# Attention of a graph network: the numbers of the near rows as 16-bit integers, fetched two groups ahead into a buffer of their own

### What does this kernel compute?

```python
def reference(x, src, dst, edge_weight1, ...):
    h = relu(layernorm(x))
    x = x + attention(h, Wq, bq, Wk, bk, Wv, bv, src, dst)     # the stage that changes
    h = relu(layernorm(x))
    x = x + hyperbolic_messages(h, edge_weight1, edges=(src, dst), ...)
    return x

def attention(x, ..., src, dst):
    q, k, v = x @ Wq + bq, x @ Wk + bk, x @ Wv + bv            # reshaped to (n, 8, 32)
    scores = einsum('ehd,ehd->eh', q[src], k[dst]) / sqrt(32)
    m = segment_max(scores, dst)
    e = exp(scores - m[dst])
    z = segment_sum(e, dst)
    return segment_sum(v[src] * (e / z[dst])[:, :, None], dst).reshape(n, 256)
```

### Which lines change?

The first sort casts its row numbers to int16 too and stores them in a new array `numbers`, beside the float32 marks, which the ends of the penalties still need. The attention broadcasts from `numbers` (256 KB a group) into a tile `near_no` of two places, issued two groups ahead of the rest of SyncE's work for a group; it waits for the Abs of the group two before. Abs reads `near_no` and writes `hotT`, and ScalarE now waits itself until the matmuls have read the columns of two groups before.

```diff
--- before.py
+++ after.py
@@ -411,7 +411,6 @@
              "lines_out", "lk_out"))
         self.got_in = ctx.gather_sem(m, f"{tag}_got_in")
         if weighed:
-            self.near_no = sb("near_no", [P, SC, SPAN, P], I16)
             self.wv, self.w_copied, self.w_moved, self.w_turned = (sem(n) for n in ("dve_w", "w_copied", "w_moved", "w_turned"))
         else:
             self.edge, self.pens = sb("edge", [P, 2, SC], F32), sb("pens", [P, SC, SPAN, PEN], F32)
@@ -451,6 +450,7 @@
         part_i = sb("part_i", [P, 2, SC, SPAN, P], I32)
         spread = part_i.rearrange("p n j i e -> p (n j i e)")[:, 0:RT * P].bitcast(F32).rearrange("p (j e) -> p j e", e=P)
         part = sb("part", [P, 2, SC, SPAN, P], F32)
+        near_no = sb("near_no", [P, SC, SPAN, P], I16)
         scol_dst = sb("scol", [P, SC * P * SPAN * 2], I32)
         scol_src = guest.x.rearrange("p n b d -> p (n b d)")[:, 0:SC * P * SPAN * 3].bitcast(I32)
         pk, pw = pb("pk", [P, 2, 512]), pb("pw", [P, 2, 512])
@@ -516,7 +516,9 @@
                              part[:, 0].rearrange("s j i e -> s j (i e)")).then_inc(D.lk_out, 16)
                 sp.dma_start(D.e.marks[0:1, P - 1:P], m.minus[0:1, 0:1]).then_inc(D.lk_out, 16)
                 sp.dma_start(D.e.marks[0:1, P + N:P + N + 1], m.minus[0:1, 0:1]).then_inc(D.lk_out, 16)
-                sp.wait_ge(D.lk_out, 48)
+                sp.dma_start(D.e.numbers.rearrange("o (j s x) -> s (o j) x", s=P, x=SPAN * P),
+                             near_no.rearrange("s j i e -> s j (i e)")).then_inc(D.lk_out, 16)
+                sp.wait_ge(D.lk_out, 64)
                 for n, first in enumerate((P - 1, P + SPAN * P)):
                     ends = D.e.marks[0:1, first:first + N].rearrange("o (j s x) -> s (o j) x", s=P, x=SPAN * P)
                     sp.dma_start(D.edge[:, n, :], ends[:, :, 0], allow_slow_non_contiguous=True).then_inc(D.edge_in, 16)
@@ -535,7 +537,7 @@
                 store_offsets(S)
                 sp.wait_ge(S.cut, 1)
                 sp.dma_start(S.e.lk.rearrange("o (j s x) -> s (o j) x", s=P, x=SPAN * P),
-                             S.near_no.rearrange("s j i e -> s j (i e)")).then_inc(S.lk_out, 16)
+                             near_no.rearrange("s j i e -> s j (i e)")).then_inc(S.lk_out, 16)
                 for j in range(SC):
                     sp.dma_start(S.e.w[0:1, j * SPAN * P * P:(j + 1) * SPAN * P * P].rearrange("o (s i n) -> s (o i) n", i=SPAN, n=P),
                                  got_of(S)[:, j, :, 1, :].bitcast(F32)).then_inc(S.lines_out, 16)
@@ -693,7 +695,7 @@
                     elif step == 3:
                         dve.wait_ge(o.got_in, 16 * SC)
                         if o is S:
-                            dve.wait_ge(D.lk_out, 48)
+                            dve.wait_ge(D.lk_out, 64)
                         ln.mark(V.tensor_single_scalar(part_i[:, 0], got[:, :, :, 0, :], WORD, ALU.logical_shift_right))
                         ln.mark(V.tensor_single_scalar(part_i[:, 1], got[:, :, :, 0, :], (1 << WORD) - 1, ALU.bitwise_and))
                         ln.wait(1)
@@ -702,9 +704,8 @@
                         ln.mark(V.tensor_tensor(join(part[:, 0]), join(part_i[:, 0]), lift_all, ALU.subtract))
                         ln.wait(1)
                         ln.mark(V.tensor_copy(part[:, 1], part_i[:, 1]))
-                        if o.weighed:
-                            ln.wait(1)
-                            ln.mark(V.tensor_copy(o.near_no[:, :, :, :], part[:, 0]))
+                        ln.wait(1)
+                        ln.mark(V.tensor_copy(near_no[:, :, :, :], part[:, 0]))
                         ln.wait()
                         dve.sem_inc(o.cut, 1)
                     elif step == 4:
@@ -1755,6 +1756,7 @@
         hotT = m.tab_c[:, 2 * SLOT:2 * SLOT + 2 * G * P].rearrange("p (t n) -> p t n", t=2)
         prod = m.tab_c[:, 2 * SLOT + 2 * G * P:2 * SLOT + 2 * G * P + G * DIM].rearrange("p (k d) -> p k d", d=DIM)
         COLS = BODY
+        near_no = sb("near_no", [P, 2, G * P], I16)
         col = sb("col", [P, COLS, G, 2], I32)
         hot = sb("hot", [P, 2, G, P])
         pv = sb("pv", [P, 2, G, HEADS, HD])
@@ -1809,11 +1811,16 @@
                         sp.wait_ge(weighed, 2 * t.plus(-COLS).n + 2)
                     sp.dma_start(col[:, t.h, :, :], edges.cols[:, bass.ds(t.n * G, G), :]).then_inc(col_in[t.h], 16)
 
+                def fetch_near(t):
+                    if not t.exists():
+                        return
+                    if t.plus(-2).exists():
+                        sp.wait_ge(far_cols, t.plus(-2).n + 1)
+                    sp.dma_start(near_no[:, t.h % 2, :], edges.numbers[:, bass.ds(t.n * (G * P), G * P)].to_broadcast([P, G * P])).then_inc(bc_in[t.h % 2], 16)
+
                 def fetch(t):
                     fetch_col(t.plus(2))
-                    if t.plus(-2).exists():
-                        sp.wait_ge(kx_in, t.plus(-2).n * SG + SG)
-                    sp.dma_start(hotT[:, t.h % 2, :], edges.lk[:, bass.ds(t.n * (G * P), G * P)].to_broadcast([P, G * P])).then_inc(bc_in[t.h % 2], 16)
+                    fetch_near(t.plus(2))
                     if t.h % WG == 0:
                         if t.plus(-BODY).exists():
                             sp.wait_ge(readied, t.plus(-BODY).window * 3 + 3)
@@ -1823,7 +1830,9 @@
                                      edges.pens[bass.ds(t.window * WSTEPS, WSTEPS), P + 1:P + 3].unsqueeze(0).to_broadcast([HEADS, WSTEPS, 2])).then_inc(pen_in[t.wslot], 16)
 
                 fetch_col(Turn(0, 0))
+                fetch_near(Turn(0, 0))
                 fetch_col(Turn(0, 1))
+                fetch_near(Turn(0, 1))
                 each_turn(sp, fetch, 0)
 
             @block.gpsimd
@@ -1934,7 +1943,9 @@
                     if not t.exists():
                         return
                     act.wait_ge(bc_in[t.h % 2], t.turns(2) * 16)
-                    A.activation(hotT[:, t.h % 2, :], hotT[:, t.h % 2, :], ACT.Abs, bias=m.minus_lane[:, 0:1]).then_inc(far_cols, 1)
+                    if t.plus(-2).exists():
+                        act.wait_ge(kx_in, t.plus(-2).n * SG + SG)
+                    A.activation(hotT[:, t.h % 2, :], near_no[:, t.h % 2, :], ACT.Abs, bias=m.minus_lane[:, 0:1]).then_inc(far_cols, 1)
                     act.wait_ge(far_cols, t.n + 1)
                     A.activation(hotT[:, t.h % 2, :], hotT[:, t.h % 2, :], ACT.Relu, scale=-1.0, bias=one).then_inc(hotT_in, 1)
 
@@ -2649,7 +2660,7 @@
                     e.w = dr(f"{tag}_weights", (1, steps * span * P))
                 else:
                     e.marks = dr(f"{tag}_marks", (1, P + steps * span * P + span * P))
-                    e.lk = e.marks[:, P:]
+                    e.numbers = dr(f"{tag}_near", (1, steps * span * P), I16)
                     e.pens = dr(f"{tag}_penalties", (steps * span, PEN))
             sort_both(nc, m, by_dst, by_src)
         m.low, m.tab_c = sb("low", [P, TW + TAB]), sb("tab_c", [P, TAB])
```

### What did one profiled run look like?

One profiled execution on the slowest core, in us unless ns is written; L12 is line 12 of the kernel. 1 busy time (PEld: TensorE's weight loads), 2 busy tenths in 40 slices (PEclk: granted clock), 3 DMA queues, 4 the chain that ended last, 5 costly groups with the idle time before them and its releaser, 6 DMA issues. The chain is left out here.

```text
span 3887.2 us, 62551 instructions
## 1 busy us (share of the span) xinstructions
PE 3038.1 (78%) x12662; PEld 2372.8 (61%) x12663; DVE 3414.9 (88%) x9099; ACT 2221.0 (57%) x5983; POOL 2042.6 (53%) x2409
## 2 busy tenths in 40 slices
PE   3756565378788777787847699999999999999595
PEld 2434333356566555565636578888888888888363
DVE  7899999589999989999976499999999999999576
ACT  3226554155555555555547577777767776777266
POOL 1000000277777777777710377777777777776002
PEclk8667766689999989999968899999999999999797
DMA  2111000478787878877835576666666666665611
GB/s 56 41 57 42 14 27 14 150 248 244 237 242 241 240 234 240 244 236 240 248 105 157 163 201 195 186 189 185 191 186 186 184 192 187 180 189 160 125 29 53
DMA packets 294625, 635.08 MB, mean 163 GB/s; under 512 B 77585, under 2 KB 146514, under 8 KB 294048
## 3 DMA queue, kind: packets, MB, share of 16 engines
q0 software_dynamic: 141312, 463.96, 40.5%
q1 hardware_dynamic: 152994, 168.11, 15.7%
HBM read 587.26 MB, written 44.65 MB: 163 GB/s over the span
## 5 line engine op out<-in xcount | busy, mean ns | idle before, releaser
L2276 POOL DMA_INDIRECT area<-d_xr,ms_col x880 | 891.4, 1013 | 520.5 <-DMA ms_col<-by_src_edge_cols 233.1
L1839 POOL DMA_INDIRECT low<-d_qv,at_col x528 | 558.1, 1057 | 191.3 <-issue 160.2
L2369 PE MATMUL ms_near_a<-low,ms_hotT 128*128 x1760 | 531.8, 383 | 49.0 <-issue 21.5
L2370 PE MATMUL ms_near_c<-tab_c,ms_hotT 128*128 x1760 | 525.9, 380 | 0.0
L1885 PE MATMUL at_out<-at_pv,at_hot 128*128 128x264 f32 x1760 | 521.6, 423 | 3.7 <-DVE area L2051 3.0
L1865 PE MATMUL at_kx<-area,tab_c 128*128 x1760 | 495.8, 409 | 31.3 <-ACT tab_c L1939 20.1
L1839 POOL DMA_INDIRECT tab_c<-d_qv,at_col x352 | 380.3, 1080 | 112.0 <-issue 106.0
L1865 PEld LDWEIGHTS at_kx<-area,tab_c 128*128 128x128 f32 x1760 | 352.7, 205 | 109.9 <-issue 53.0
L2369 PEld LDWEIGHTS ms_near_a<-low,ms_hotT 128*128 128x128 f32 x1760 | 328.7, 189 | 117.1 <-issue 71.2
L2389 PE MATMUL ms_out<-ms_more,ms_hot 128*128 128x257 f32 x1408 | 369.6, 386 | 22.8 <-DVE ms_hot L2503 22.4
L1885 PEld LDWEIGHTS at_out<-at_pv,at_hot 128*128 128x128 f32 x1760 | 336.2, 204 | 68.9 <-issue 11.2
(11 more groups left out here) (357 smaller groups left out, 6397.1 us busy)
## 6 DMA issues: line engine op xcount, KB each, us to landing
tab_c<-by_dst_marks SPq DMA_DIRECT2D x110, 512.0 KB, 5.4
ms_near_no<-by_src_near SPq DMA_DIRECT2D x110, 224.0 KB
area<-d_xr,ms_col POOLq DMA_INDIRECT x880
d_qv<-qkv_rows SPq DMA_DIRECT2D x10, 1120.0 KB, 5.0
low<-d_qv,at_col POOLq DMA_INDIRECT x528, 4.1
d_xr<-mid_hm SPq DMA_DIRECT2D x5, 1128.8 KB, 5.5
tab_c<-d_qv,at_col POOLq DMA_INDIRECT x352
qkv_x<-in_x_dram SPq DMA_DIRECT2D x5, 1120.0 KB
```

The source lines that it names most:

```text
L1839: pool.indirect_dma_start(out=ring[t.slot][:, k, :], out_offset=None, in_=m.d_qv, in_offset=bass.IndirectOffsetOnAxis(ap=col[:, t.h, k, 0: ...
L2276: pool.indirect_dma_start(out=far_rows(t, p)[:, k, :], out_offset=None, in_=m.d_xr, in_offset=bass.IndirectOffsetOnAxis(ap=col[:, t.h, SPA ...
L2369: TE.matmul(near_a[:, (SPAN * p + k) % 4, 0:TW], rows, m.tab_a[:, bass.ds(at, TW)], start=True, stop=True)
L2370: last = TE.matmul(near_c[:, p % 2, k * DIM:(k + 1) * DIM], rows, m.tab_c[:, bass.ds(at, DIM)], start=True, stop=p % 2 == 0)
```

### What were the times without the change?

| | before |
|---|---|
| time, median of 3 runs | 3892.61 us (3892.53 to 3893.68) |
| profiled execution: its time, span | 3888.98 us, 3887.2 us |
| attention, first to last broadcast | 742.7 to 1943.8 us |
| 850 to 1900 us: DVE busy | 987.3 us of 1050 |
| 850 to 1900 us: DMA, mean | 240 GB/s, of which 198.36 MB by gathers, 53.29 MB by other transfers |
| broadcast, issue to landing, median | 5.4 us |
| gather, issue to landing, min, median and max | 3.4, 4.1 and 6.2 us |

### What did the forecast say?

The prediction took GpSimd's gathers to pace the attention, eight making a group's 11.1 us. With 0 us for the attention and 0.8 us added to 3892.6 us, it forecast 3893.4 us, range 3880 to 3901 us.

### Did it help?

Run time stayed within half a per cent, up by 0.45%.

| | before | after |
|---|---|---|
| time, median of 10 runs | 3890.78 us (3878.64 to 3894.51) | 3907.53 us (3898.46 to 3915.77) |
| ratio, 95% interval | | 1.0045 (1.0032 to 1.0059) |
| profiled execution: its time, span | 3888.98, 3887.2 us | 3900.17, 3898.3 us |
| first gather of the attention | 744.7 us | 744.3 us |
| end of its last addition | 1997.3 us | 2008.9 us |

The change made the kernel 17 us slower. In the two traces the attention begins at the same moment and ends 11.6 us later, and the rest of the span keeps that distance. First the view of the earlier trace rows, of the changed kernel: GpSimd's groups from 850 to 1900 us, as count, busy, mean ns, idle before.

A forecast was written before the change was run, and what follows sets the result against it.

The forecast's parts named there:

- the term of 0 us for the attention: Attention: halving the broadcast and removing ScalarE's waits for it lies off the path GpSimd's gathers set, so 0 us.
- VectorE's waits without a named cause: Attention, VectorE's first product: 22 us of unnamed waits, 42 us in all, could at most shrink, for some 3870 us.
- An engine that issues without a stop gets no faster: Attention, GpSimd's gathers: rows landing earlier through less traffic would not speed up GpSimd; only 9 us waited for ring slots.
- ScalarE's waits: Attention: ScalarE's 131 us of waits for the broadcast go, but it then waits for the chain of maxima; 0 us.
- Less traffic: Attention broadcasts: about 24 of 252 MB less from 850 to 1900 us; gathered rows may land earlier, without gain.
- The sort: First sort: one added VectorE cast of 128x1024, about 0.7 us, and a fourth transfer ahead of the edges' loads, covered.
- The slower case: Attention: later fetch delays columns queued behind it, holding GpSimd 0.2 us in each of 55 windows; 3904 us; slower: 0.13.

### Why was the prediction wrong?

The prediction said no change (3893 us, with 3880 to 3901 us as its range); the median is 3907.53 us, 0.45% slower (1.0032 to 1.0059), outside the range. The main cause is the new moment of the broadcasts. Moved back to the old moment, with all else of the change kept, the kernel took 3894.1 us (1.0007 of before, 0.9995 to 1.0019).

- **The step that failed** is the term of 0 us for the attention. The prediction asked which waits of ScalarE the change takes away and found them off the path. For a later fetch it had one rival only, columns that come late, and it took VectorE's waits without a named cause (22 us) as something that could only shrink. All six of those waits are the pause at VectorE's jump back. With the two that the profile puts down to TensorE, VectorE stood still there for 28.6 us before and for 36.8 us with the change. "An engine that issues without a stop gets no faster" is true of GpSimd, but such an engine can get slower. It did issue almost without a stop (9 us of waits for a free slot of the ring in 1050), but VectorE, which frees the slots, was only 63 us short of full in the same stretch. With the change the ring waits went to 23.0 us, and 757 gathers became 748. In a turn of ten groups GpSimd's gathers took as long as before (86.2 and 86.0 us), so the 1.2 us by which its turn grew are waits.
- **The collision, about half of the loss.** VectorE jumps back once in ten groups and then stands still before its next instruction, 3.0 to 3.3 us in seven of eight cases, with no semaphore to wait for. The new moment puts a broadcast 0.25 to 1.3 us ahead of each of the eight jumps, and the pause becomes 4.0 to 4.8 us, 8.2 us more in sum. An added broadcast at the jump did the same to the kernel before (4.1 to 5.1 us), one in the middle of the turn did not (3.0 to 3.6 us). Without the messages stage the change costs 14.6 us (2472.8 against 2458.2 us), and holding that one broadcast in ten off the jump brings 7.3 us back (2465.5 us). The pause is a fetch of instructions: in each of them one 8 KB packet of the profile's instruction queue starts, and VectorE goes on about 1.8 us later, with the change as before. What the broadcast shifts is the packet's start, from 1.5 to 2.5 us behind the jump in the mean. The Trainium skill, page "Runtime: NRT & Kernel Launch", section "Instruction fetch mechanics", says that a taken branch whose target isn't in the two blocks held by the engine forces a DMA fetch before execution goes on. The trace agrees with it: the packet is there in each pause, and engines with short turns (ScalarE 187 rows, GpSimd about 133 in the attention) jump back in 0.25 to 0.31 us, and the same engines with the longer turns of the messages stage (433 and 349 rows) in 2.8 to 4.5 us. Where the fetch is held up by the broadcast's packets isn't shown.
- **The other half stays open.** Two things can hold it: the nine other broadcasts at the new moment, and the sort's added cast and store. The record points at the second for a good part. With these two alone the kernel took 3897.9 us, 6 us over before (1.0003 to 1.0029), where the prediction had 0.8 us. And each kernel with the added cast shows two short waits of VectorE in every turn of its attention, 0.28 and 0.48 us, which no kernel without it has, 6 us over the eight turns. Against it stands the kernel with the broadcasts at the old moment, which has the same sort and was only 2.3 us over before, with an interval that reaches from 2 us under it to 7 us over it. No run takes the sort's part out and leaves the new moment in.
- **ScalarE's waits** gave nothing back, as predicted: its 131 us for the broadcast went into its wait for the chain of maxima (338.3 to 481.6 us).
- **Less traffic** gave nothing, as predicted: 225 MB for 252 MB and gathers landing in 3.8 for 4.1 us, and with the broadcasts at their old moment the kernel with less traffic still was no faster than before.
- **The sort:** the cast took 0.68 us as predicted, and not even that is seen at the start of the attention (744.3 us after, 744.7 us before). What the sort's part costs shows behind that point, as said above; the sum had no term for it.
- **The slower case** named in advance had a time near the measured one (3904 us), by coincidence: its way was columns that come late to GpSimd. The changed kernel shows no wait of GpSimd for columns from 850 to 1900 us, only for the weighing.

### What carries over to other kernels?

When a change moves a transfer in time, list what else stands at its new place, and that includes the jumps back of the loops: here a long loop turn on an engine close to full had a fixed pause there, and a transfer of 256 KB ahead of it made it a third longer. Idle time without a named cause is a place to look before the forecast, for it can grow as well as shrink. Where two engines are within some per cent of full and share a ring, a delay of the one can hold up the other. Where the stages behind vary by more than the effect, time the stage without them: that showed a loss of 14.6 us and about half of it given back, where whole runs differed by 3 us with intervals that overlap. And list the waits by place and by kernel before they are put down to a cause: a count that rose with the change (6 to 17) had risen with its smallest part alone.

### What did the runs show of the hardware?

- A jump back costs VectorE 2.95 to 3.3 us in a quiet attention, at 452 rows a turn; TensorE, with 583 rows in a turn, jumps in 0.27 to 0.30 us. The other queue of the kind "instruction" (queue 8, packets of 16 KB) has none between 953 and 1878 us in the trace of before, so TensorE seems to fetch nothing in its loop; that this queue is TensorE's is inferred. "Issue", or a releaser that was done before, is what the profile prints for this pause.
- The pause ends about 1.8 us after one 8 KB packet of queue 14, kind "instruction", has started (1.78 to 2.29 us at the 88 jumps of eleven traces). Its start is 1.07 to 2.20 us behind the jump without a broadcast close ahead, but for one at 2.86 us, and 1.97 to 3.26 us with a broadcast issued 0.25 to 1.5 us ahead.
- A gather issued while VectorE weighs v takes up to twice as long. Of the kernel before, the timeline of VectorE and then of GpSimd:

```profile
1325.04 1.22 DVE L2009 TENSOR_TENSOR at_pv<-tab_c,at_pw 128x1024 f32<-128x1024 f32 x1
```

```profile
1325.25 1.83 POOL L1839 DMA_INDIRECT tab_c<-d_qv,at_col  x1 [0.31 <-issue]
1327.38 0.95 POOL L1839 DMA_INDIRECT tab_c<-d_qv,at_col  x1 [0.30 <-issue]
```

The first gather ends 0.82 us after the weighing. So do 163 of the 176 gathers that take over 1.05 us in that trace; the other 13 end 0.82 us after a product of VectorE on the sums (L2019). Over the attention that is 102 us of GpSimd's time above 0.95 us a gather, in a stage that GpSimd paces. The Trainium skill, page "SBUF — State Buffer", section "Terms", tells of a port pair that VectorE and GpSimd can only hold in turn; the trace agrees with it as far as these ends go.
